# A graph network and a mixture of experts on one core: slot tables from one-hot products, token rows gathered for each expert, and unread products in TensorE's pauses

**Trace summary.** One profiled execution on the slowest core, in us unless ns is written; L12 is line 12 of the kernel. 1 busy time (PEld: TensorE's weight loads), 2 busy tenths in 40 slices (PEclk: granted clock), 3 DMA queues, 4 the chain that ended last, 5 costly groups with the idle time before them and its releaser, 6 DMA issues. The chain is left out here.

```text
span 1641.1 us, 26152 instructions
## 1 busy us (share of the span) xinstructions
PE 1358.5 (83%) x7423; PEld 840.1 (51%) x7424; DVE 739.0 (45%) x2435; ACT 374.4 (23%) x659; POOL 220.7 (13%) x255
## 2 busy tenths in 40 slices
PE   2566666666999879999998979999997997089996
PEld 0122333333455545555555845555555886079996
DVE  5689999998500360101002430110103776167874
ACT  0012333333100240101002420110103333044552
POOL 1000000000000120000002400000003331634332
PEclk9757777777899889999999989999998998589998
DMA  0011223232310462201204631210208511544551
GB/s 13 10 39 48 78 79 83 79 82 67 82 58 0 130 185 80 79 0 40 60 11 148 176 110 39 79 39 0 71 0 277 174 43 60 167 142 149 169 164 49
DMA packets 136356, 137.83 MB, mean 84 GB/s; under 512 B 11824, under 2 KB 128276, under 8 KB 135145
## 3 DMA queue, kind: packets, MB, share of 16 engines
q1 hardware_dynamic: 131833, 128.53, 26.0%
q0 software_dynamic: 4464, 8.59, 1.6%
HBM read 69.08 MB, written 50.63 MB: 73 GB/s over the span
## 5 line engine op out<-in xcount | busy, mean ns | idle before, releaser
L1032 PE MATMUL banks<-AT,work 128*128 (+2 forms) x3220 | 615.5, 352 | 0.0
L1032 PEld LDWEIGHTS banks<-AT,work 128*128 (+1 forms) x3220 | 313.2, 97 | 301.3 <-issue 1.5
L464 PE MATMUL win_ps<-work 128*128 128x391 f16 x747 | 230.3, 449 | 145.5 <-DVE work L372 105.6
L368 DVE TENSOR_SCALAR work<-work 128x391 f16<-128x391 f16 x747 | 238.4, 319 | 44.9 <-PE win_ps L464 43.5
L746 DVE TENSOR_SCALAR work<-banks,scale 128x446 f32<-128x446 f32 x30 | 20.5, 683 | 516.4 <-PE banks L1038 514.9
L372 DVE TENSOR_SCALAR work<-work 128x128 f16<-128x128 f16 x747 | 189.7, 254 | 0.3 <-issue 0.2
L464 PEld LDWEIGHTS win_ps<-work 128*128 128x128 f16 x747 | 64.8, 113 | 229.4 <-DVE work L372 139.5
L440 ACT ACTIVATE work<-win_ps 128x391 f16<-128x391 f32 x200 | 99.7, 498 | 300.6 <-PE win_ps L464 299.4
L718 POOL TENSOR_TENSOR agg_lo<-work,agg_hi 128x512 fp32r<-128x512 f32 (+3 forms) x75 | 80.9, 1080 | 563.0 <-ACT agg_hi L885 563.0
L870 ACT ACTIVATE work<-banks,scale 128x447 f32<-128x447 f32 (+1 forms) x40 | 25.3, 633 | 536.7 <-PE banks L1038 532.9
L1056 PE MATMUL banks<-w_hi,agg_hi 128*128 128x512 f32 (+1 forms) x250 | 103.9, 415 | 25.6 <-POOL agg_lo L718 25.6
(11 more groups left out here) (198 smaller groups left out, 1457.3 us busy)
## 6 DMA issues: line engine op xcount, KB each, us to landing
AT<-work SPq DMA_DIRECT2D x200, 97.8 KB, 3.2
AT<-in_L_ffn_w SPq DMA_DIRECT2D x16, 1024.0 KB, 6.6
h_dram<-work SPq DMA_DIRECT2D x48, 256.0 KB, 2.4
work<-agg_dram SPq DMA_DIRECT2D x24, 512.0 KB, 4.0
agg_dram<-work SPq DMA_DIRECT2D x40, 223.0 KB, 2.9
work<-h_dram SPq DMA_DIRECT2D x8, 1088.0 KB
agg_dram<-work SPq DMA_DIRECT2D x30, 223.5 KB, 3.7
slots_in<-AT SPq DMA_DIRECT2D x1, 3870.0 KB
```

The lines of the kernel that those rows point to most:

```text
L368: dve.tensor_scalar(src_hots[:, ring, g, 0:SC], iota_row[:, 0:SC], low_of[:, bass.ds(first + g, 1)], None, ALU.is_equal)
L464: return pe.matmul(win_ps[:, q % WBUF, 0:SC], dst_hots[:, ring, g, :], src_hots[:, ring, g, 0:SC], start=first, stop=last, skip_group_chec ...
L1032: pe.matmul(banks[:, c, 0:CS[c + 1] - CS[c]], parts[n % 2][:, part, bass.ds(d, 1), :].rearrange("p a f -> p (a f)"), AT[:, bass.ds(d, 1), ...
```

**Timings so far.**

| what | value |
|---|---|
| median of three runs | 1644.09 us (1642.71 to 1644.17) |
| the profiled execution | 1642.82 us |
| its span in the profile | 1641.1 us |
| mean granted clock of TensorE | 0.895 |
| PE busy | 1358.5 us, 83% of the span |
| VectorE busy | 739.0 us, 45% |
| GpSimd busy | 220.7 us, 13% |
| 1385 to 1407 us | PE busy 3.90 us, granted clock 0.51 |
| 1407 to 1442 us | PE busy 1.89 us, granted clock 0.50 |
| 1500 to 1600 us (experts) | PE busy 100.00 us, granted clock 1.00 |
| 414 to 418 us (an aggregation begins) | 12 matmuls, granted clock 0.50 |
| 422 to 430 us (the same, later) | 44 matmuls, granted clock 1.00 |
| 1300 to 1360 us (the third GEMM) | DMA share 0.16 |

**Task.**

```python
def reference(x, src, dst, ...):
    edge_index = jnp.stack([src, dst])
    x = x + gnn(layernorm(x), edge_index, W1, b1, W2, b2, W3, b3, Wfc, bfc)
    x = x + ffn(layernorm(x), gate_w, gate_b, w1, b1, w2, b2)
    return x

def gnn(x, edge_index, ...):            # N = 3125 nodes, 50000 edges and self loops
    for W, b in ((W1, b1), (W2, b2), (W3, b3)):      # 256 -> 512 -> 512 -> 512
        h = x @ W
        x = relu(segment_sum(h[col] * norm[:, None], row, num_segments=N) + b)
    return x @ Wfc + bfc                # 512 -> 256

def ffn(x, gate_w, gate_b, w1, b1, w2, b2):          # E = 8 experts, D = 256, F = 1024
    C = max(1, math.ceil(1.25 * T / E))              # 489 slots of an expert
    probs = softmax(x @ gate_w + gate_b)
    idx = argmax(probs, axis=-1)
    prb = take_along_axis(probs, idx[:, None], axis=1)[:, 0]
    one_hot = jax.nn.one_hot(idx, E)
    pos = (cumsum(one_hot, axis=0) * one_hot).sum(-1).astype(int32) - 1
    kept = pos < C
    buf = zeros((E, C, D)).at[idx, where(kept, pos, C)].set(x, mode='drop')
    hmid = relu(einsum('ecd,edf->ecf', buf, w1) + b1[:, None, :])
    ybuf = einsum('ecf,efd->ecd', hmid, w2) + b2[:, None, :]
    y = ybuf[idx, minimum(pos, C - 1)] * (prb * kept)[:, None]
    return nan_to_num(y, nan=0.0, posinf=10000.0, neginf=-10000.0)
```

**Patch.** The scatter of xn2 rows to a table of slots in DRAM is gone, and so are the blanking of that table and the loading of each expert's slots from it. In its place VectorE makes two one-hot arrays for every token tile: one over the 32 columns (expert and block of 128 slots), multiplied with the token's number and with its weight, and one over the 128 lanes. 25 products on TensorE turn them into a table of tokens and one of weights for all slots. x2 and xn2 are saved side by side in one DRAM table of 2 KB rows, group by group during the third GEMM, and x2 is also written to the output there. For each expert GpSimd gathers four blocks of such rows; the half from xn2 is what the transposes read, the half from x2 goes to the last sum. Finally, TensorE runs products of the identity matrix, whose results nobody reads, in the pauses ahead of each aggregation, each GEMM and the first expert, in fixed numbers.

```diff
+BUSY_BEFORE_AGG = (12, 44, 44)
+BUSY_BEFORE_GEMM = (31, 31, 46)
+BUSY_BEFORE_EXPERTS = 24
...
-        t["slots_in"] = nc.dram_tensor("slots_in", (SLOTS, ROW), F32).ap()
-        t["x2_dram"] = nc.dram_tensor("x2_dram", (N, D), F32).ap()
+        t["rows_dram"] = nc.dram_tensor("rows_dram", (N, 2 * D), F32).ap()
...
+                def save_rows(g):
+
+                    a, b = g * LT, min(NT, (g + 1) * LT)
+                    sp.wait_ge(xn_set, b)
+                    full = min(b, NT - 1)
+                    for dram, lo, tiles, done in ((t["rows_dram"], 0, x2, t["rows_saved"]),
+                                                  (t["rows_dram"], D, xn2, t["rows_saved"]),
+                                                  (io["out"], 0, x2, t["x_shown"])):
+                        if full > a:
+                            sp.dma_start(dram[a * P:full * P, lo:lo + D].rearrange("(t p) d -> p t d", p=P),
+                                         tiles[:, a:full, 0:D]).then_inc(done, 16)
+                        if b == NT:
+                            sp.dma_start(dram[full * P:N, lo:lo + D], tiles[0:LAST, full, 0:D]).then_inc(done, 16)
+
                 for g in range(NG + 3):
+                    if layer == 2 and g >= SAVE_LAG:
+                        save_rows(g - SAVE_LAG)
...
-                    if layer == 2 and g == 7:
-                        sp.wait_ge(zeros_set, 1)
-                        full = SLOTS // P * P
-                        sp.dma_start(t["slots_in"][0:full, :].rearrange("(a p) d -> p a d", p=P),
-                                     zeros.rearrange("p (a d) -> p a d", a=1).to_broadcast([P, SLOTS // P, ROW])
-                                     ).then_inc(slots_blank, 16)
-                        sp.dma_start(t["slots_in"][full:SLOTS, :], zeros[0:SLOTS - full, :]).then_inc(slots_blank, 16)
...
-            sp.wait_ge(slots_blank, 32)
+                if layer == 2:
+                    for g in range(NG - SAVE_LAG + 3, NG):
+                        save_rows(g)
...
+            def keep_busy(count):
+
+                for _ in range(count):
+                    pe.matmul(banks[:, 7, 0:P], ident[:, :], ident[:, :], start=True, stop=True)
...
+                keep_busy(BUSY_BEFORE_AGG[layer])
...
+                keep_busy(BUSY_BEFORE_GEMM[layer])
...
-            def load_slots(e):
-                if e >= 2:
-                    sp.wait_ge(out_rows_set, ST * (e - 1))
-                sp.dma_start(xs[e % 2][:, 0:ST - 1, :], whole(slots_in, e, "full")).then_inc(xs_landed[e % 2], 16)
-                sp.dma_start(xs[e % 2][0:slot_rows(ST - 1), ST - 1, :],
-                             whole(slots_in, e, "rest")).then_inc(xs_landed[e % 2], 16)
-
-
-            for dram, done in ((x2_dram, x_saved), (io["out"], x_shown)):
-                sp.dma_start(dram[0:(NT - 1) * P, :].rearrange("(t p) d -> p t d", p=P),
-                             x2[:, 0:NT - 1, :]).then_inc(done, 16)
-                sp.dma_start(dram[(NT - 1) * P:N, :], x2[0:LAST, NT - 1, :]).then_inc(done, 16)
-            sp.wait_ge(scattered, 16 * NT)
-            load_slots(0)
-            load_slots(1)
...
-                if e + 2 < NE:
-                    load_slots(e + 2)
...
-            pool.wait_ge(target_set, 4)
-            for tile in range(NT):
-                m = rows(tile)
-                pool.indirect_dma_start(
-                    out=slots_in[:, :], out_offset=bass.IndirectOffsetOnAxis(ap=scatter_idx[0:m, tile:tile + 1], axis=0),
-                    in_=xn2[0:m, tile, :], in_offset=None, bounds_check=SLOTS - 1, oob_is_err=False,
-                ).then_inc(scattered, 16)
-            pool.wait_ge(scattered, 16 * NT)
-            pool.memset(x_rows, 0.0).then_inc(x_rows_blank, 1)
+            pool.wait_ge(t["rows_saved"], 16 * 2 * (NG + (LT > 1 and NT % LT == 0)))
+            pool.memset(slot_rows_in, 0.0).then_inc(rows_blank, 1)
 
             def fetch(e):
 
-                pool.wait_ge(token_idx_set, e + 1)
                 if e >= 2:
                     pool.wait_ge(out_rows_set, ST * (e - 1))
                 for s in range(ST):
                     m = slot_rows(s)
                     pool.indirect_dma_start(
-                        out=x_rows[0:m, e % 2, s, :], out_offset=None, in_=x2_dram[:, :],
-                        in_offset=bass.IndirectOffsetOnAxis(ap=token_idx[0:m, e % 2, s:s + 1], axis=0),
+                        out=slot_rows_in[0:m, e % 2, s, :], out_offset=None, in_=rows_dram[:, :],
+                        in_offset=bass.IndirectOffsetOnAxis(ap=slot_token[0:m, e * ST + s:e * ST + s + 1], axis=0),
                         bounds_check=N - 1, oob_is_err=False,
-                    ).then_inc(x_rows_in[e % 2], 16)
-
-            pool.wait_ge(x_rows_blank, 1)
-            pool.wait_ge(x_saved, 32)
+                    ).then_inc(rows_in[e % 2], 16)
+
+            pool.wait_ge(rows_blank, 1)
+            pool.wait_ge(slots_set, 1)
             fetch(0)
-            pool.wait_ge(x_shown, 32)
+            pool.wait_ge(t["x_shown"], 16 * (NG + (LT > 1 and NT % LT == 0)))
             for e in range(NE):
                 if e + 1 < NE:
                     fetch(e + 1)
...
-                        out_offset=bass.IndirectOffsetOnAxis(ap=token_idx[0:m, e % 2, s:s + 1], axis=0),
+                        out_offset=bass.IndirectOffsetOnAxis(ap=slot_token[0:m, e * ST + s:e * ST + s + 1], axis=0),
...
+            then(dve.tensor_scalar(part, pos, P + 0.5, None, ALU.is_gt))
+            for s in range(2, ST):
+                then(dve.scalar_tensor_tensor(out=part, in0=pos, scalar=s * P + 0.5, in1=part, op0=ALU.is_gt,
+                                              op1=ALU.add))
+            dve.scalar_tensor_tensor(out=column, in0=idx8, scalar=float(ST), in1=part, op0=ALU.mult, op1=ALU.add)
+            then(dve.scalar_tensor_tensor(out=lane, in0=part, scalar=-float(P), in1=pos, op0=ALU.mult, op1=ALU.add))
+            dve.tensor_tensor(in_column, columns.rearrange("p (o c) -> p o c", o=1).to_broadcast([P, NT, NE * ST]),
+                              column.rearrange("p (t o) -> p t o", o=1).to_broadcast([P, NT, NE * ST]), ALU.is_equal)
+            then(dve.tensor_tensor(lane, lane, kept, ALU.mult))
+            for n, value in enumerate((token, weight[:, :])):
+                dve.tensor_tensor(column_values[:, :, n, :], in_column,
+                                  value.rearrange("p (t o) -> p t o", o=1).to_broadcast([P, NT, NE * ST]),
+                                  ALU.mult).then_inc(values_set, 1)
+            for tile in range(NT):
+                dve.tensor_scalar(lane_hots[:, tile, :], lanes, lane[:, tile:tile + 1], None,
+                                  ALU.is_equal).then_inc(lanes_set, 1)
...
+            dve.wait_ge(slots_found, 1)
+            then(dve.tensor_scalar(slot_empty[:, :], banks[:, 6, 0:NE * ST], 0.0, float(N + 1), ALU.is_equal, ALU.mult))
+            dve.scalar_tensor_tensor(out=slot_token[:, :], in0=banks[:, 6, 0:NE * ST], scalar=-1.0,
+                                     in1=slot_empty[:, :], op0=ALU.add, op1=ALU.add).then_inc(slots_set, 1)
+            dve.tensor_copy(slot_weight[:, :], banks[:, 6, NE * ST:2 * NE * ST]).then_inc(slots_set, 1)
...
-            def tokens_of(e):
-
-                def then_slot(ins):
-                    slot_steps[0] += 1
-                    ins.then_inc(slot_step, 1)
-                    dve.wait_ge(slot_step, slot_steps[0])
-
-                dve.wait_ge(xs_landed[e % 2], 32 * (e // 2 + 1))
-                if e >= 2:
-                    dve.wait_ge(out_rows_out, 16 * ST * (e - 1))
-                then_slot(dve.tensor_scalar(filled[:, :], xs[e % 2][:, :, D], 0.0, None, ALU.is_gt))
-                then_slot(dve.scalar_tensor_tensor(out=slot_token[:, :], in0=xs[e % 2][:, :, D], scalar=-1.0,
-                                                   in1=nobody[:, :], op0=ALU.add, op1=ALU.subtract))
-                then_slot(dve.tensor_tensor(slot_token[:, :], slot_token[:, :], filled[:, :], ALU.mult))
-                dve.tensor_tensor(token_idx[:, e % 2, :], slot_token[:, :], nobody[:, :], ALU.add).then_inc(token_idx_set, 1)
-                dve.wait_ge(token_idx_set, e + 1)
-
...
-                    tokens_of(e + 1)
...
-                                             scalar=xs[e % 2][0:m, s, D + 1:D + 2], in1=x_rows[0:m, e % 2, s, :],
+                                             scalar=slot_weight[0:m, e * ST + s:e * ST + s + 1],
+                                             in1=slot_rows_in[0:m, e % 2, s, 0:D],
...
+            pe.wait_ge(values_set, 2)
+            for tile in range(NT):
+                pe.wait_ge(lanes_set, tile + 1)
+                mm = pe.matmul(banks[:, 6, 0:2 * NE * ST], lane_hots[:, tile, :],
+                               column_values[:, tile, :, :].rearrange("p v c -> p (v c)"), start=(tile == 0),
+                               stop=(tile == NT - 1))
+            mm.then_inc(slots_found, 1)
+
```

(71 more changed lines are left out.)

**After the run.** The edit saved 1.6% of the run time.

The changed kernel takes 1616.84 us (median of 4 runs, 1613.75 to 1617.76) against 1644.13 us for the kernel before in the same runs: 27.3 us less, a ratio of 0.9838 (95% interval 0.9826 to 0.9851). The forecast was 1615 us.

The account below looks back on a forecast made before the run. The prediction took TensorE at the full clock to bound the expert loop. Its terms, 23 + 3 + 12 - 1 - 8 = 29 us less, gave 1615 us, likely 1602 to 1629.

Parts of the forecast that it names:

- stalls between experts: Between experts, gathered rows land 11 to 13 us after release against 10.7 available: six stalls of 0.5 to 2.5 us, together 8.
- way from the softmax to the first transposes: Ahead of the experts, replacing 25 scatters and the slot reload lets the first transposes begin at about 1416, 23 us earlier.
- slot tables: From the weights to slot numbers: small operations, three products, lane rows, table products and two table operations, 10 us in all.
- 25 lane rows: Ahead of the experts, within the new way to the slots: estimated at 3 to 5 us.
- The gathers: Ahead of the first transposes: four gathers of 1.5 us, then a landing of 3 to 5 us.
- first expert at the full clock: First expert's transposes and first layer cost 10.7 and 0.8 instead of 12.9 and 1.9 us, 3 us less.
- pauses of the graph layers: Filled pauses return 2.7 us in each of three aggregations, some 2 in each GEMM of layers 1 and 2: 12 us.
- first layer's GEMM: GEMM of layer 0: filling the pause returns almost nothing, because VectorE limits there.
- overrun: In the filled pauses: the counts about fill them; 1 us is taken off the gain.
- row saves: They move under the third layer's GEMM, where DMA has room; no cost was counted.
- strongest way to slower: Gathers land 6 us late in each expert, clock falling in those waits: 36 us stall and more, 1655 us; slower 0.04.

**Why the prediction was right.**

The forecast was 1615 us, in a range of 1602 to 1629; the kernel takes 1616.84 instead of 1644.13, a ratio of 0.9838 (0.9826 to 0.9851). The cause is twofold, and each half was run alone. With the unread products put at zero, the changed kernel took 1629.8 us, 12.6 less than the kernel before: that is the new way to the slots, less the stalls between experts that it brings. With the unread products alone in the pauses of the kernel before, it took 1630.9 us, 11.4 less: that is TensorE's clock, since the first 14 products of the first aggregation then take 2.82 us instead of 5.39. The second run lacks the 24 unread products ahead of the first expert; with them the changed kernel takes 205.0 us from the first transposes to the end, without them 206.8.

The sum of the forecast was near in part by luck. Its terms were 23 + 3 + 11 - 8 = 29 us; in the profiles they are 18.9 + 1.1 + 11.2 - 4.2 = 27.0. The first two gave 6.0 us too little, and the stalls, which cost 3.8 less than forecast, made up for most of it.

**The way from the softmax to the first transposes** was to become 23 us shorter and became 18.9 us shorter (52.2 to 33.3). The 25 scatters, one every 1.28 us, and the reload of the slots had been most of that way. It was not the 6.3 MB of stores beside them: in the kernel before with these stores alone moved under the third GEMM the time stayed (ratio 0.9997, 0.9987 to 1.0007), though the DMA share beside the scatters fell from 0.90 to 0.12. The mis-sized term is the slot tables: weights to slot numbers was to take 10 us and took 15.8 (1384.83 to 1400.6). VectorE's 25 lane rows (the one-hot arrays over the lanes) took 5.0 us, within the estimate, but the 25 products, which start with the first of these rows, took 10.9 us, where the forecast had 1.5 for them and two small operations. They ran at a granted clock of 0.50 throughout, 0.44 us each, so TensorE and not VectorE set the end. The gathers were right: 8.5 us from the slot numbers to the first transposes, forecast 9 to 11.

**The first expert at the full clock** was to give 3 us and gave 1.1. The 24 unread products did lift the clock, from 1404 us on, and the transposes took 1.06 instead of 1.89 us. But TensorE then waited 1.3 us for rows and 1.6 us for the split of the transposed rows into high and low parts (so the code has it; the profile names nothing that ended this wait), the clock was at 0.50 again from 1412 to 1415, and the first layer took 12.39 us, 0.5 less than before. The step that failed: the forecast let the products ahead of the first expert keep the clock up through the two waits that follow. How much of the 1.1 us would hold is open. The same layer took 12.31 to 12.89 us in three kernels with the same code there and no unread products ahead of it (the kernel before, also with its pauses filled and with its stores moved), and with a third buffer the clock fell at the transposes, which took 1.75 us behind the same 24 products.

**The pauses of the graph layers** were to give 12 us less 1 and gave 11.2: the softmax starts at 1375.87, not 1387.03, and at 1387.57 again without the unread products. Where the first GEMM begins, the granted clock is 1.00 (556 to 558 us), where it was 0.50 (557 to 560 us). The three aggregations, each with the pause behind it, gave 2.3, 1.7 and 2.2 us, the three GEMMs likewise 1.3, 2.2 and 2.2. The first layer's GEMM, for which almost nothing was expected, gave 1.3. The overrun came where 12 products filled the first pause: the aggregation started 0.7 us later.

**The stalls between experts** were to cost 8 us in six places and cost 4.2 in four. The mechanism was the one named: the gather for the next expert waits for the last row sum of the expert before the one at work, then come a scatter, four gathers and the landing. In four experts the transposes started 1.06, 1.26, 0.96 and 0.08 us after the layer ahead of them had ended, and took 0.2 us longer each. With a third buffer, so that the gather starts one expert earlier, all these waits were gone, and the expert stage took 201.7 us from the first transposes, where it had 205.0. The whole kernel took 1614.86 us, which the times do not tell apart from 1616.84.

**The row saves** were free in the third GEMM, as said: it takes 141.5 us with them and 141.6 without them (both with unread products). They do have a cost behind it: GpSimd blanks the buffers for the gathered rows when the last save has landed, and that holds one VectorE operation ahead of the slot tables up by 0.6 us (0.80 instead of 0.18).

The strongest way to slower, gathers 6 us late with the clock falling in each wait, did not come: the waits were 1.3 us at most and the clock stayed at 1.00 from 1425 to 1600 us.

**What to carry to other kernels.**

Where TensorE pauses and then runs for long, look at the granted clock behind the pause: 1.3 to 2.3 us came back behind each of six pauses for unread products in a count fitted to each; where the count was too high, the next stage began 0.7 us later, which takes a good part of that back. When a serial chain of descriptors is replaced by products, price the products at the clock that they will find, not at the one of the busy stages. When a load moves from late use to early use, compare the time from its release to its new reader in the steady state; a buffer more removes the waits (3.3 us here), if its upkeep is kept off the critical path; here its blanking took 1.5 us back.

**What the runs showed of the hardware.**

Not all work on TensorE lifted its clock. In the changed kernel the 25 table products ran from 1389.25 to 1400.16 us without a gap and the clock stayed at 0.50; it rose only in the unread products behind them, at 1404.8 us, and was at 0.50 again behind the waits for rows and for their split. The stretches of the changed kernel:

```profile
1392.00:1396.00 4.00, 4.00 (x21) 4.00 (x20) 2.45 (x14) 0.00 (x0) 0.00 (x0) 0.50 0.00 0
1396.00:1400.00 4.00, 4.00 (x21) 4.00 (x20) 0.00 (x0) 0.00 (x0) 0.00 (x0) 0.50 0.02 4
...
1404.00:1408.00 4.00, 3.82 (x31) 3.63 (x30) 0.00 (x0) 0.00 (x0) 3.08 (x4) 0.91 0.93 330
...
1412.00:1415.00 3.00, 3.00 (x8) 2.46 (x9) 0.00 (x0) 0.29 (x1) 0.42 (x1) 0.50 0.19 53
```

With 16 more unread products ahead of the table products, the clock was at 1.00 when these began, behind a gap of 1.77 us, and fell to 0.50 while they ran (0.68 from 1390 to 1394 us and 0.50 from 1394 to 1398, the engine busy 4.00 of 4 us in both). They took 9.13 us instead of 10.91, and the kernel's 1614.68 us cannot be told from 1616.84. What sets the table products apart was not tried, nor what that gap did.

A blanking on GpSimd held up some VectorE operations. In the changed kernel, GpSimd's timeline and then VectorE's:

```profile
1381.25 3.51 POOL L1219 MEMSET AT<- 128x4096 f32 x1 [3.15 <-DMA rows_dram<-AT]
```

```profile
1383.60 0.36 DVE L1291 TENSOR_REDUCE work<-work 128x25 f32<-128x200 f32 x1
1383.99 0.80 DVE L1292 TENSOR_SCALAR work<-work 128x25 f32<-128x25 f32 x1
1384.83 0.19 DVE L1293 TENSOR_TENSOR weight<-prob,work 128x25 f32<-128x25 f32 x1
```

The comparison with one tensor input (L1292), 0.18 us before the change, took 0.80 us and ended at 1384.79, when the blanking ended (1384.76). The reduction ahead of it (L1291), which has one input too, ran beside the same blanking in 0.36 us, as before the change. With a third buffer for the gathered rows there is a second blanking, and the next comparison waits for it, while the product of two tensors between them does not. GpSimd's timeline of that kernel and then VectorE's:

```profile
1381.61 3.51 POOL L1223 MEMSET AT<- 128x4096 f32 x1 [3.17 <-DMA rows_dram<-AT]
1385.05 1.84 POOL L1224 MEMSET work<- 128x2048 f32 x1
```

```profile
1385.18 0.19 DVE L1300 TENSOR_TENSOR weight<-prob,work 128x25 f32<-128x25 f32 x1
1385.29 1.64 DVE L1301 TENSOR_SCALAR work<-work 128x25 f32<-128x25 f32 x1
```

That is where 1.5 us of the third buffer's gain of 3.3 us went. The Trainium skill, "SBUF — State Buffer", section "SBUF: two separate sides", says that VectorE and GpSimd share a pair of ports as an exclusive lock for a whole instruction, which binds VectorE's operations in a two-port mode, and those with two SBUF inputs only against a GpSimd operation that reads SBUF. The traces agree with the lock: 0.80 and 1.64 us for operations of 0.18, to the end of a blanking, which reads nothing, and 0.19 for the one with two inputs. In which mode the operations ran no run here shows.
